# Layer 1's masked attention with four-way tiled scores and values on TensorE

**Profiler page.** How to read it: one execution, slowest core, us unless ns; L and a number is a source line. 1 busy time by engine, 2 the same in 40 slices (tenths; PEclk the granted TensorE clock), 3 DMA queues, 4 the chain that set the end, 5 groups by cost and what they waited for, 6 DMA issues and landing times.

```text
span 1161.6 us, 16113 instructions
## 1 busy us (share of the span) xinstructions
PE 1099.8 (95%) x5884; PEld 930.7 (80%) x5884; DVE 620.3 (53%) x1125; ACT 497.0 (43%) x1176; POOL 369.9 (32%) x311
## 2 busy tenths in 40 slices
PE   7999899999999999999999999999998999996792
PEld 5888788888888888888888887777877889885582
DVE  6612355554555554555554576475756676666322
ACT  4322355545555545555545464312234444444130
POOL 2401333333333333333333254360252222206203
PEclk9999999999999999999999999999999999996696
DMA  9737332222222222322222333100123122213445
GB/s 298 229 110 228 115 99 84 82 82 82 91 93 90 82 83 82 92 100 82 82 82 82 95 96 100 55 19 1 37 84 120 28 61 60 60 55 109 154 154 181
DMA packets 97373, 113.86 MB, mean 98 GB/s; under 512 B 12360, under 2 KB 55112, under 8 KB 97296
## 3 DMA queue, kind: packets, MB, share of 16 engines
q1 hardware_dynamic: 94816, 104.71, 28.7%
q0 software_dynamic: 2480, 8.13, 2.0%
HBM read 79.76 MB, written 28.84 MB: 93 GB/s over the span
## 4 chain that ended last, share of the span: by engine, by line
PE 77%; SPq 8%; DVE 6%; DMA 3%; POOL 2%; issue 2%; ACT 1%; POOLq 0%; DVEq 0%; ACTq 0%
PE PS L405 23%; PE PS L407 22%; PE PS L406 22%; SPq L587 8%; PE PS L1511 4%; PE PS L1691 2%; PE PS L1680 1%; DMA arena<-late 1%; PE PS L1668 1%; PE PS L1406 1%; DVE stats L1038 1%; POOL Xscr L772 1%; POOL arena L719 1%; PE PS L1760 1%; DVE arena L1163 1%
## 5 line engine op out<-in xcount | busy, mean ns | idle before, releaser
L405 PE MATMUL PS<-arena 128*128 128x512 f32 (+2 forms) x1140 | 426.6, 374 | 18.3 <-DVE arena L1032 7.5
L407 PE MATMUL PS<-arena 128*128 128x512 f32 (+2 forms) x1140 | 421.1, 369 | 0.0
L406 PE MATMUL PS<-arena 128*128 128x512 f32 (+2 forms) x1124 | 415.0, 369 | 0.0
L405 PEld LDWEIGHTS PS<-arena 128*128 128x128 f32 x1140 | 217.6, 191 | 56.7 <-issue 12.6
L407 PEld LDWEIGHTS PS<-arena 128*128 128x128 f32 x1140 | 217.2, 190 | 36.9
L406 PEld LDWEIGHTS PS<-arena 128*128 128x128 f32 x1124 | 214.6, 191 | 33.1
L680 POOL TENSOR_TENSOR work<-work,rinv 128x1024 f32<-128x1024 f32 x64 | 121.3, 1895 | 337.1 <-DVE rinv L1133 337.1
L862 ACT ACTIVATE work<-PS,nmax 128x256 f32<-128x256 f32 x256 | 118.9, 469 | 67.7 <-DVE nmax L1117 67.7
L1117 DVE TENSOR_REDUCE nmax<-PS 128x2 f32<-128x512 f32 x128 | 87.7, 686 | 80.8 <-PE PS L407 80.8
L855 ACT CAST arena_end<-PS 128x512 fp32r<-128x512 f32 x64 | 37.5, 586 | 177.3 <-PE PS L407 177.3
L405 PE MATMUL PS<-arena,arena_end 128*128 128x512 f32 x264 | 108.6, 411 | 2.2 <-DVE arena_end L1126 1.5
(11 more groups left out here) (151 smaller groups left out, 1341.5 us busy)
## 6 DMA issues: line engine op xcount, KB each, us to landing
arena<-Kscr SPq DMA_DIRECT2D x64, 256.0 KB, 3.0
arena<-Vscr SPq DMA_DIRECT2D x64, 256.0 KB, 2.6
raw<-in_Wq SPq DMA_DIRECT2D x32, 256.0 KB, 3.5
Kscr<-arena SPq DMA_DIRECT2D x32, 256.0 KB, 2.5
Vscr<-arena SPq DMA_DIRECT2D x32, 256.0 KB, 2.7
raw<-in_Wo SPq DMA_DIRECT2D x32, 256.0 KB, 3.6
raw<-in_expertT SPq DMA_DIRECT2D x32, 256.0 KB, 3.0
arena<-late SPq DMA_DIRECT2D x256, 16.0 KB, 1.8
```

Source lines behind the costliest of these rows:

```text
L405: pe.matmul(acc, w[0], m[0], start=first, stop=False)
L406: pe.matmul(acc, w[0], m[1], start=False, stop=False)
L407: return pe.matmul(acc, w[1], m[0], start=False, stop=last)
```

**Starting point.**

| what | value |
|---|---|
| time, median of 3 runs (lowest to highest) | 1165.75 us (1163.36 to 1166.65) |
| the profiled execution's own time | 1163.3 us |
| its span in the trace | 1161.6 us |
| PE busy / DVE / ACT / POOL in the span | 1099.8 / 620.3 / 497.0 / 369.9 us |
| stretch 940 to 1000 us (attention of layer 1): PE, DVE, ACT, POOL busy | 59.71, 40.88, 27.70, 14.75 of 60 us, granted clock 1.00 |
| stretch 1050 to 1070 us (last block, choice of experts): PE busy | 10.95 of 20 us, granted clock 0.63 |
| stretch 1070 to 1162 us (experts): PE busy | 63.33 of 92 us, granted clock 0.76 |
| first transpose of probabilities starts / last maximum of scores starts | 871.3 / 1045.6 us |

**Reference program.**

```python
def _L1_xattn_ref(q, k, v, w_q, w_k, w_v, w_out, mask):
    N_HEAD, D_MODEL, N_KV_GROUPS = 32, 512, 8          # D_HEAD = 16, H_PER_G = 4
    ...
    query = (q @ w_q.T).reshape(b, n, N_HEAD, D_HEAD).transpose(0, 2, 1, 3)
    query = query.reshape(b, N_KV_GROUPS, H_PER_G, n, D_HEAD)
    key = (k @ w_k.T).reshape(b, s, N_KV_GROUPS, D_HEAD).transpose(0, 2, 1, 3)
    value = (v @ w_v.T).reshape(b, s, N_KV_GROUPS, D_HEAD).transpose(0, 2, 1, 3)
    scores = jnp.einsum('bghnd,bgsd->bghns', query, key) / D_HEAD ** 0.5
    scores = jnp.where(mask, scores, jnp.finfo(scores.dtype).min)
    attention = jax.nn.softmax(scores, axis=-1)
    out = jnp.einsum('bghns,bgsd->bghnd', attention, value)
    out = out.transpose(0, 3, 1, 2, 4).reshape(b, n, D_MODEL)
    return out @ w_out.T

x = x + tanh(g_xattn[0]) * _L0_xattn_ref(_layernorm(x), ctx, ...)
x = x + tanh(g_ffn[0]) * _L0_ffn_ref(_layernorm(x), ...)
x = x + tanh(g_xattn[1]) * _L1_xattn_ref(_layernorm(x), ctx, ctx, ..., mask)
x = x + tanh(g_ffn[1]) * _L1_ffn_ref(_layernorm(x), ...)   # 8 experts, one chosen for each token
```

**Change tried.** A unit becomes a step of 16 heads, half a block, and there are 16 steps. The keys are kept in two copies that are zero in every second group, so that 32 rows hold one group of a parity; the scores come from four row tiles of 32 rows, each into a PSUM bank of its own, and no key blocks are copied or cleared. The mask is added by VectorE while it moves the scores out of PSUM, VectorE takes the maximum from SBUF, and GpSimd subtracts it. The values are the stationary operand in four column tiles of 32 columns, so that the result stands with features on the partitions; ScalarE copies it to SBUF and TensorE transposes it back to rows. The order of the query weights' columns changes while they are split, all experts' weights are split high on ScalarE and low on GpSimd, two to a step, and the order in which experts are loaded changes.

```diff
+M1 = 4
+SLOTS1 = H1 // G1
+QUADS1 = 2 * B
...
+        KD = region(RB, 4096).rearrange("p (s a t) -> p s a t", s=2, a=2)
...
-        ORDER = [6, 5, 7, 2, 1, 3, 4, 0]
+        ORDER = [6, 5, 7, 3, 2, 1, 4, 0]
...
-            for u in range(B * M1):
...
-                for h in range(HT1):
-                    g = (m * HT1 + h) // (H1 // G1)
-                    sp.dma_start(f32(KB[D1 * h:D1 * (h + 1), m, :, h, :]), f32(KT1[D1 * g:D1 * (g + 1), :, b * P:(b + 1) * P])
-                                 ).then_inc(kb_loaded[m], 16)
...
             pool.wait_ge(m_down, B)
-            pool.wait_ge(ln_row, 3 * B)
-            for m in range(M1):
-                pool.memset(f32(region(RB + 2048 * m, 2048)), 0.0).then_inc(kb_zero, 1)
...
+            def shift1(k, half):
+                sc = heads1(scores1(k, half))
+                pool.wait_ge(s1_max, 2 * k + half + 1)
+                pool.tensor_tensor(sc, sc, max1[:, k % 2, 8 * half:8 * half + 8].unsqueeze(2).broadcast_to([P, 8, P]),
+                                   ALU.subtract).then_inc(s1_sub, 1)
...
+                    act.activation(KD[:, part, a, :], f32(KT1[:, part, :]), ACT.Copy, scale=par1[:, a:a + 1]).then_inc(kd_made, 1)
...
+            def probs_copy(k, half):
+                for a in range(2):
+                    act.wait_ge(p1_T, 4 * k + 2 * half + a + 1)
+                    if k >= 1:
+                        act.wait_ge(o1_mm, 2 * (k - 1) + half + 1)
+                    act.copy(PT1[:, 2 * half + a, :], bank[4 + a]).then_inc(p1_copy, 1)
+
+            def exp1(k, half):
+                act.wait_ge(s1_sub, 2 * k + half + 1)
+                act.activation(scores1(k, half), scores1(k, half), ACT.Exp).then_inc(s1_exp, 1)
...
+            for k in range(QUADS1 + 3):
+                first, second, _ = tasks1(k)
+                if 1 <= k <= QUADS1:
+                    probs_copy(k - 1, 0)
+                if first is not None:
+                    rowsT_high(first)
+                if 1 <= k <= QUADS1:
+                    probs_copy(k - 1, 1)
+                if second is not None:
+                    normT_copy(second)
...
+                if k < QUADS1:
+                    exp1(k, 0)
+                if 1 <= k <= QUADS1:
+                    act.wait_ge(o1_mm, 2 * k)
+                    act.copy(rows1(k - 1), bank[6]).then_inc(o1_copy, 1)
+                if k < QUADS1:
+                    exp1(k, 1)
+                for c in range(*EX_STEPS[k]):
+                    expert_high(C_EX + c)
...
-                    dve.tensor_reduce(max1[:, w % 2, :], sc, AX_X, ALU.max).then_inc(s1_max, 1)
...
-                    dve.tensor_tensor(prob1[:, w % 4, :].rearrange("p (h t) -> p h t", h=SHARE1), sc,
-                                      max1[:, w % 2, :].unsqueeze(2).broadcast_to([P, SHARE1, P]), ALU.subtract
-                                      ).then_inc(s1_sub, 1)
...
+            def mask_add(k, half):
+                dve.wait_ge(s1_mm, k + 1)
+                if k >= 2:
+                    dve.wait_ge(p1_T, 4 * (k - 2) + 2 * half + 2)
+                    if half:
+                        dve.wait_ge(o1_back, k - 1)
+                dve.tensor_tensor(heads1(scores1(k, half)), heads1(PS[:, 2 * half:2 * half + 2, :]),
+                                  f32(maskr).unsqueeze(1).broadcast_to([P, 8, P]), ALU.add).then_inc(s1_add, 1)
+
+            def maxima1(k, half):
+                dve.wait_ge(s1_add, 2 * k + half + 1)
+                if k >= 2:
+                    dve.wait_ge(s1_sub, 2 * (k - 2) + half + 1)
+                dve.tensor_reduce(max1[:, k % 2, 8 * half:8 * half + 8], heads1(scores1(k, half)), AX_X, ALU.max).then_inc(s1_max, 1)
...
-                    pe.matmul(acc, identr, maskr, start=True, stop=False)
-                    first = SHARE1 * (w % 2)
-                    product(pe, acc, tokens(qT1[:, b // HALF], m, b % HALF * P, P), hilo(KB[:, m], slice(first, first + SHARE1)), False, True
-                            ).then_inc(s1_mm, 1)
...
+            def scores(k):
+                b, half, bb = k // 2, k // 2 // HALF, k // 2 % HALF
+                if k == 0:
+                    pe.wait_ge(q1_lo, M1)
+                    pe.wait_ge(kd_made, 4)
+                else:
+                    pe.wait_ge(s1_add, 2 * k)
...
+                for h in range(2):
+                    slot = k % 2 * 2 + h
+                    for part, (w, m) in enumerate(((0, 0), (0, 1), (1, 0))):
+                        for r in range(4):
+                            rows = slice(32 * r, 32 * r + 32)
+                            mm = pe.matmul(bank[r][:, h * 256:(h + 1) * 256],
+                                           qT1[rows, half, w, slot, bb * P:(bb + 1) * P],
+                                           KD[rows, m, :, b * P:(b + 1) * P], start=part == 0, stop=part == 2)
+                mm.then_inc(s1_mm, 1)
...
+            def values(k, half):
+                b = k // 2
+                pe.wait_ge(p1_copy, 4 * k + 2 * half + 2)
...
+                for j in range(4):
+                    at = (b * G1 + 4 * half + j) * (D1 + 1)
+                    mm = pe.matmul(bank[6][32 * j:32 * j + 32, half * 256:(half + 1) * 256], V1w[:, at:at + 32],
+                                   PT1[:, 2 * half + j // 2, j % 2 * 256:(j % 2 + 1) * 256], start=True, stop=True)
+                mm.then_inc(o1_mm, 1)
+
+            def rows_back(k):
+                pe.wait_ge(o1_copy, k + 1)
+                for half in range(2):
+                    for h in range(2):
+                        mm = pe.transpose(bank[6][:, (h * 2 + half) * P:(h * 2 + half + 1) * P],
+                                          rows1(k)[:, (half * 2 + h) * P:(half * 2 + h + 1) * P], ident[:, :])
+                mm.then_inc(o1_back, 1)
...
+            for k in range(QUADS1 + 3):
+                first, second, _ = tasks1(k)
+                if k < QUADS1:
+                    scores(k)
+                if 2 <= k < QUADS1 + 2:
+                    rows_back(k - 2)
+                if 1 <= k <= QUADS1:
+                    probs_T(k - 1, 0)
+                if first is not None:
+                    rows_T(first)
+                if 1 <= k <= QUADS1:
+                    probs_T(k - 1, 1)
+                if second is not None:
+                    norm_T(second)
...
+                if 1 <= k <= QUADS1:
+                    values(k - 1, 0)
+                if first is not None:
+                    rows_out(first)
+                if 1 <= k <= QUADS1:
+                    values(k - 1, 1)
+                if second is not None:
+                    gate1(second)
```

More of the change, by code:

```diff
@@ L269, in program @@
         mask_made = sem("mask_made")
-        kb_zero = sem("kb_zero")
-        kb_loaded = [sem(f"kb_loaded{m}") for m in range(M1)]
+        par_made = sem("par_made")
+        kd_made = sem("kd_made")
         q1_mm = sem("q1_mm")
@@ L430, in step_chunk, with q1_bank, task_bank, scores1 @@
             return hilo(Wq_r[:, at], k) if k < KT else hilo(Wo_r[:, at], k - KT)
+        def q1_bank(n):
+            return bank[n] if n < M1 else bank[4 + n % 2]
+        def task_bank(b):
+            return bank[7] if b < B - 1 else bank[3]
         def lnbank(t):
-            return bank[6 + t % 2] if t < 3 * B else bank[7]
+            return bank[6 + t % 2] if t < 3 * B else task_bank(t - 3 * B)
+        def scores1(k, half):
+            return work[:, k % 2 * 4 + 2 * half:k % 2 * 4 + 2 * half + 2, :]
+        def heads1(ap):
+            return ap.rearrange("p a (h t) -> p (a h) t", h=4)
+        def rows1(k):
+            return work[:, k % 2 * 4 + 3, :]
+        def out1():
+            return bank[6].rearrange("p (h c) -> p h c", h=16)
+        def tasks1(k):
+            first = (k - 4) // 2 if k % 2 == 0 and 4 <= k <= QUADS1 else None
+            second = (k - 5) // 2 if k % 2 == 1 and 5 <= k <= QUADS1 + 1 else None
+            third = (k - 6) // 2 if k % 2 == 0 and 6 <= k <= QUADS1 + 2 else None
+            return first, second, third
         def expert_chunk(c):
@@ L454, in up_bank @@
             return bank[(2, 3, 2, 3, 0, 1, 2, 3)[u % IT]]
+        EX_STEPS = [(2 * max(k - 1, 0), 2 * k) for k in range(11)] + [(20, 20)] * 5 + [(20, 22), (22, 24), (24, 28)]
         A = slice(None)
@@ L742, in table_link @@
                 pool.wait_ge(tables_made, steps_made[0])
[L744 to L752, removed]
@@ L768, in _ @@
+            ln_power(4 * B - 1)
+            for c in range(C_EX + EX_STEPS[QUADS1 + 1][0], C_POOL):
+                expert_low(c)
             pool.wait_ge(slots_made, 1)
@@ L973, in _ @@
[L973 to L997, removed]
@@ L998, in _ @@
+            act.wait_ge(eb_loaded, 16)
+            act.wait_ge(xscr_zero, 16 * TILES)
+            act.copy(ebias_r[:, 0], ebias).then_inc(eb_hi, 1)
             act.wait_ge(g1_T, 1)
             act.copy(onehT, PS[0:NE, 6:8, :].rearrange("p a n -> p (a n)")).then_inc(g1_copy, 1)
-            expert_high(C_ALL - expert_highs[0])
```

(103 more changed lines are left out.)

282 lines of the change are left out of this document (112 added, 170 removed).

**Outcome.** The edit saved 3.1% of the run time.

The changed kernel takes 1128.38 us (median, 1127.8 to 1130.41) against 1164.55 us before: a ratio of 0.9691, with a 95% interval of 0.9669 to 0.9714, so 36.2 us less. The forecast was 1131 us.

The account below looks back on a forecast made before the run. VectorE was to bound the attention: 15 us a block plus 1.5 us of waits a step makes 18, against about 22.4 before, saving 8 x 4.4 = 35 us with the tail unchanged: 1131 us, range 1105 to 1162.

Parts of the forecast that it names:

- Sizes of TensorE's work: Attention step of sixteen heads on TensorE: scores 0.8 or 2.7 us, values 1.0 or 3.5 us, transposes 2.2 us.
- which case would hold: Whether packed tiles overlap or run in turn on TensorE; a block falls to 12.5 to 21 us.
- Pace of a block: Layer 1's attention: VectorE sets the pace at 15 us a block; with waits, 18 us.
- the guessed waits: Hand-overs between four engines through one set of score banks: 1.5 us added to each attention step.
- the splits: Expert weight splits, counted with the subtraction as GpSimd's work in the attention, about 13 us a block together.
- Length of the stage: Layer 1's attention, eight blocks: 18 us a block, saving 8 x 4.4 = 35 us.
- The tail: Work of the last block after the attention: stays near 23 us.
- The way to a loss: Attention tiles do not overlap and waits drop TensorE to half clock: 12 us steps, about 1178 us; slower 0.11.
- the removed key copies: Loads of key blocks in the attention: end on no wait of length, so give nothing of their own.

**Why the prediction was right, and what it had not seen.**

The prediction gave 1131 us; the kernel took 1128.38 us, 36.2 us less than before (ratio 0.9691, 0.9669 to 0.9714). **Main cause.** Before, TensorE set the pace: it was busy for all of the 22.46 us of a block of 128 tokens, at full clock. Score products in four row tiles and value products in four column tiles leave about 13 us of that work (13.93 us busy). A ring of waits through VectorE, GpSimd, ScalarE and TensorE, 17.86 us a turn, takes over as the pace. Two runs bear this out: with all score products put into one row tile the kernel took 1149.0 us, 20.7 us more, and with the values product alone put back to what it was the kernel took 1165.0 us, all of the gain. In both the granted clock fell too, so these figures are longer work and lower clock together. The second run also undid the exchange of operands with the column tiles; what the column tiles give by themselves was not tried.

**Sizes of TensorE's work: right.** The prediction gave the scores of a step 0.8 us if four tiles overlap and 2.7 us if not, and the values 1.0 or 3.5 us. Measured were 0.91 us to the next start for the 24 score products (0.98 us of span) and 3.13 us of span for the same 24 in one tile; the values took two halves of 0.57 us. No run measured the value products in turn. The prediction left open which case would hold; the trace answers that the row tiles overlap. The Trainium skill's "TensorEngine Tiling (Array Packing)", section Key Properties, says that different tiles can load weights and multiply in parallel; the trace agrees, 0.98 against 3.13 us.

**Pace of a block: right in size, wrong in its owner.** The prediction had VectorE set the pace with 15 us of work, and 3 us of waits a block added by guess, 18 us in all. Measured were 17.86 us, of which VectorE was busy 15.28 (GpSimd 13.27, forecast 13). So the work was sized right, and that the guessed waits came out at 2.6 us is luck, as no row stood behind them. But VectorE's work alone does not set the turn: with GpSimd's subtraction left out and VectorE's passes all kept, the kernel took 1105.9 us, 22.5 us less, and a turn fell to 15.2 us. The subtraction stands in the ring with its 1.90 us, once a block, and another 0.70 us came off VectorE's normalization, which took 1.40 us beside a busy GpSimd and 0.70 us there. So the added waits were links of one chain, of which each could be shortened by itself. One such link was no part of the attention: the splitting of the experts' weights, which the change spreads over ScalarE and GpSimd, two to a step. At full clock two turns beside it took 17.84 and 17.86 us, and the turn behind it 15.98 us; 1.0 us of the difference is weight copies ahead of ScalarE's copies of the probabilities, 0.9 us is the same normalization (0.54 instead of 1.40 us). The prediction counted the splits as GpSimd's work beside the ring, not as a link in it. This is read from one trace; no run moved the splits elsewhere.

**Length of the stage: 43 us less, where the prediction took 35.** The sum took eight blocks at a steady 18 us, 144 us. The sixteen steps took 134 us. From the first step to the fifth, with no output projection yet, the steps started 8.1 us apart on average, the turns fell to 16.8 and 16.0 us as the expert splits ended, and the last step counts here only up to its maximum.

**The tail: missed.** The prediction kept the 23 us behind the last maximum. It took 33.2 us instead of 23.5. Of the 9.7 us, 6.9 lie ahead of the last block's residual: the transposes, output projection, residual and normalization of the last two blocks now follow one another (residuals at 1010.56 and 1020.97 us), and the last projection runs partly at the lower clock. The other 2.8 us lie behind it, where the last block's choice stands on VectorE behind the experts' bias, which waits for four weight copies on ScalarE. In the chain of waits of the changed kernel:

```profile
1024.99 1.41 DVE hrow L1388
...
1029.19 1.14 ACT arena L996 x2
1030.33 0.52 ACT arena_end L1042
1030.87 1.22 DVE arena_end L1432
...
1033.29 1.19 DVE chosen L1331
```

L1388 is the last block's normalization, L996 the weight copies, L1042 and L1432 the bias, L1331 the end of the choice. The two misses, 8 us too little gain in the stage and 10 us too little cost in the tail, nearly cancel. That the forecast came within 3 us is therefore luck in part; its terms were less exact than their sum.

**What the prediction counted as a price and did not see as a cause: the granted clock.** It summed TensorE's work at full clock, and expected the lower clock only where waits leave TensorE idle. By that sum the mask product was 64 x 0.23 = 15 us of saving, and a values product left as it was would have fitted under the ring (about 16.6 us a block against 17.9). The times show neither. The kernel before without its mask product took 1175.9 us, 11.5 us more than with it: a block at full clock did fall to 20.69 us from 22.46, but others ran at 0.80 and took 26.24, and the clock of the attention was 0.87 instead of 0.98. The changed kernel with its values undone ran its attention at 0.79, and a block took 21.1 to 23.1 us. Nor did the clock go by idle time in these traces: it was 1.00 from 925 to 994 us of the changed kernel with TensorE busy 56.4 of 69 us, and 0.78 in a turn of the undone values with TensorE busy 22.26 of 23.02 us. The way to a loss that the prediction named was tiles that do not overlap and a TensorE idle enough for half clock; in fact undoing the values alone went all the way back to the time before while the score tiles still overlapped (0.98 us for the 24 products at full clock).

**What stays open.** How exactly the 36.7 us of the undone values part between longer work and lower clock. That the clock has a share is shown: the same count of value products, 32 columns wide instead of 17, took 1159.3 us instead of 1165.0, and a turn took 23.0 us at a clock of 0.78, 21.4 at 0.84 with either width, and 19.9 at 0.91. An estimate from these turns: with the two levels, half and full, a turn of 21.4 us at 0.84 has 6.8 us at half clock. Products of 512 columns started 0.43 us apart at the lower level and 0.23 us at the higher in the changed kernel (from 1017.51 and 1008.31 us), so that work would take 3.7 us at full clock, and the turn 18.2 us; the turns at 0.78 and 0.91 give 18.3 and 18.2. Against the mean of 22.0 us in the five turns from 913.48 to 1023.43 us that is 3.8 us a block, some 30 us for eight blocks, so by this estimate most of the loss is the clock. It takes TensorE as never waiting. No run reached the undone values at full clock: 64 dead products of 512 columns ahead of the scores left the stretch 867 to 1040 us at 0.81 (1172.4 us), and between the values at 0.79 (1174.5 us). That the removed key copies, the other order of the experts, or the mask's move to VectorE within the packed kernel gave anything of their own was not tried.

**What to carry to other kernels.**

Products that use 32 rows of the array ran four at a time here, and the gain was the smaller of two things: the work that was freed, and the distance to the next ring of waits, which is read from the chain by following one turn from a piece to the same piece of the next block. Look in the ring for side work that only shares an engine with it, and compare a turn with that work and one without. Before counting TensorE's dropped work as time, read the granted clock of the stretch: a variant with fewer or narrower products may run at the lower level and lose what it saved. When a stage gets shorter, follow the last block to its end by itself, since tasks that were hidden beside the stage can come to stand behind it.

**What the runs showed of the hardware beyond what was expected.**

- The order of products over four row tiles made no difference: 24 products took 0.98 us with the tiles alternating and 1.00 us with the six of a tile together, though the same count in one tile took 3.13 us.
- TensorE's granted clock fell while TensorE was busy nearly all the time. In the kernel before without the mask product it was busy 187 of 193 us and was granted 0.87; with the values undone it was busy 158 of 173 us and was granted 0.79. With the values undone, the falls from 940 to 1000 us came in the run of 32 value products: its timeline has a half of the values at 953.20 for 1.86 us at full clock, 32 value products at 963.83 for 4.77 us (3.64 us for the same at 1028.96, at full clock), and the eight gate products behind them at 968.44 for 1.85 us instead of 1.06 us at full clock. The changed kernel kept 1.00 from 925 to 994 us with TensorE busy only 56.4 of 69 us.
- VectorE's normalization of 512 elements took 0.54 us with GpSimd idle (981.26 in the changed kernel) and 1.40 us beside GpSimd's split of expert weights (946.55). It stands in the ring, so GpSimd's side work is felt there.
